# Expert results added straight to the output by an indirect transfer per tile, in place of a store, a gather and an addition

## The diff under test

Rows become 260 values wide (ROW): the last four hold the token's number, written once into YA, and NOWHERE in slots without a token. With that each tile of rows, once loaded, carries the addresses of its own results. The residual H is stored to the output first. In the loop, each tile's result goes by an indirect transfer with an addition (compute_op=add) from res to the output's rows; addresses out of bounds are skipped. RS, the gathers, VectorE's addition and the final stores are gone. A row buffer and a result buffer are written again only after the tile's transfer has landed (placed), rows are loaded four tiles ahead instead of six, and ScalarE's loop is written out instead of being a loop on the device.

```diff
@@ -1406,6 +1406,8 @@
 SLOT_TILES = 64
 assert T + EXPERTS - 1 < SLOT_TILES
 GONE = -3e38
+ROW = E + 4
+NOWHERE = 1 << 20
 
 
 def projection(nc, g, O, OQ, os, b_proj):
@@ -1516,7 +1518,7 @@
         wd = w[:, 2 * EC * HIDDEN:].rearrange("p (c n) -> p c n", c=HC)
         Y, yT, hT = sb("Y", [P, TB, E]), sb("yT", [P, 2, EC, S], F16), sb("hT", [P, 2, HC, S], F16)
         gate, h = sb("gate", [P, 2, S]), sb("h", [P, 2, S])
-        zero = sb("zero", [P, 16, E])
+        zero = sb("zero", [P, 16, ROW])
         sem = lambda n: g.sem("f_" + n)
         normed, turned, y_hi, y_lo, up_done, silu_done, h_ready, h_hi, h_lo, down_done, added = (
             sem(n) for n in ("normed", "turned", "y_hi", "y_lo", "up_done", "silu_done", "h_ready",
@@ -1527,14 +1529,15 @@
 
         @block.sync
         def _(sp):
-            sp.wait_ge(zero_made, 1)
+            sp.wait_ge(zero_made, 2)
             for n in range(SLOT_TILES // 16):
                 sp.dma_start(YS[n * 16:(n + 1) * 16].rearrange("a p e -> p a e"), zero[:]).then_inc(zeroed, 16)
             sp.wait_ge(zeroed, SLOT_TILES)
 
         @block.gpsimd
         def _(pool):
-            nc.gpsimd.memset(zero[:], 0.0).then_inc(zero_made, 1)
+            nc.gpsimd.memset(zero[:, :, 0:E], 0.0).then_inc(zero_made, 1)
+            nc.gpsimd.memset(zero[:, :, E:].bitcast(I32), NOWHERE).then_inc(zero_made, 1)
 
         @block.tensor
         def _(pe):
@@ -1918,7 +1921,7 @@
 
 
 
-UNROLL, LEAD = 8, 6
+UNROLL, LEAD = 8, 4
 
 
 def choose_experts(nc, g, YA, chosen, router_wT, router_b):
@@ -1943,12 +1946,13 @@
 
         @block.gpsimd
         def _(pool):
+            nc.gpsimd.iota(YA[:, :, E:ROW].bitcast(I32), pattern=[[P, T], [0, ROW - E]], base=0, channel_multiplier=1)
             nc.gpsimd.iota(left[:], pattern=[[-1, EXPERTS]], base=EXPERTS, channel_multiplier=0).then_inc(left_ready, 1)
             with pool.Fori(0, B // 2) as n:
                 for half in range(2):
                     b = n * 2 + half
                     pool.wait_ge(normed, b * TB + TB)
-                    nc.gpsimd.tensor_copy(YA[:, bass.ds(b * TB, TB), :], Y[:, half]).then_inc(kept, 1)
+                    nc.gpsimd.tensor_copy(YA[:, bass.ds(b * TB, TB), 0:E], Y[:, half]).then_inc(kept, 1)
 
         @block.tensor
         def _(pe):
@@ -2117,22 +2121,22 @@
             v.tensor_copy(b1s[:], g.PS[0:EH, 5, 0:SLOT_TILES])
 
 
-def expert_tiles(nc, g, out, YA, YS, RS, slots, tile_expert, b1s, W12):
+def expert_tiles(nc, g, out, YA, YS, slots, tile_expert, b1s, W12):
 
 
 
     with ExitStack() as c:
         sb = lambda n, s, d=F32: c.enter_context(nc.sbuf_tensor("e_" + n, s, d))
-        y, w = sb("y", [P, UNROLL, E]), sb("w", [P, UNROLL, EC * EH + E])
+        y, w = sb("y", [P, UNROLL, ROW]), sb("w", [P, UNROLL, EC * EH + E])
         yT, hT, res = sb("yT", [P, 2, EC, P]), sb("hT", [P, 2, P]), sb("res", [P, UNROLL, E])
         sem = lambda n: g.sem("e_" + n)
         scattered, ones_made, turned, copied, h_done, h_ready, y_done, res_ready = (sem(n) for n in (
             "scattered", "ones_made", "turned", "copied", "h_done", "h_ready", "y_done", "res_ready"))
-        added, written, cleared = sem("added"), sem("written"), sem("cleared")
+        written, cleared = sem("written"), sem("cleared")
 
         w_in = [sem(f"w_in{j}") for j in range(UNROLL)]
-        y_in, stored = ({j: sem(f"{n}{j}") for j in range(0, UNROLL, 2)} for n in ("y_in", "stored"))
-        gathered = [sem(f"gathered{b}") for b in range(B)]
+        y_in = {j: sem(f"y_in{j}") for j in range(0, UNROLL, 2)}
+        placed = [sem(f"placed{j}") for j in range(UNROLL)]
         block = c.enter_context(nc.Block())
         BODIES = SLOT_TILES // UNROLL
         two_tiles = lambda ap, s: ap[bass.ds(s, 2)].rearrange("a p e -> p a e")
@@ -2150,13 +2154,12 @@
                 sp.wait_ge(y_done, s + 1)
                 sp.dma_start(w[:, j], W12[bass.ds(e, 1)].rearrange("a p n -> (a p) n")).then_inc(w_in[j], 16)
 
+            o = out.rearrange("b (t p) e -> b p t e", p=P)
+            for b in range(B):
+                sp.dma_start(o[b], g.H[:, b * TB:(b + 1) * TB, :]).then_inc(written, 16)
             with sp.Fori(0, BODIES) as i:
                 for j in range(UNROLL):
                     load(i * UNROLL + j, j)
-            o = out.rearrange("b (t p) e -> b p t e", p=P)
-            for b in range(B):
-                sp.wait_ge(added, b + 1)
-                sp.dma_start(o[b], YA[:, b * TB:(b + 1) * TB, :]).then_inc(written, 16)
             sp.wait_ge(written, 16 * B)
 
         @block.gpsimd
@@ -2165,13 +2168,16 @@
             for t in range(T):
                 nc.gpsimd.indirect_dma_start(out=rows, out_offset=bass.IndirectOffsetOnAxis(ap=slots[:, t:t + 1], axis=0),
                                              in_=YA[:, t, :], in_offset=None).then_inc(scattered, 16)
-            for j in range(0, UNROLL, 2):
-                pool.wait_ge(stored[j], 16 * BODIES + 16)
-            rows = RS.rearrange("a p e -> (a p) e")
-            for t in range(T):
-                nc.gpsimd.indirect_dma_start(out=YA[:, t, :], out_offset=None, in_=rows,
-                                             in_offset=bass.IndirectOffsetOnAxis(ap=slots[:, t:t + 1], axis=0)
-                                             ).then_inc(gathered[t // TB], 16)
+            pool.wait_ge(written, 16 * B)
+            rows = out.rearrange("b s e -> (b s) e")
+            for s in range(SLOT_TILES):
+                j = s % UNROLL
+                pool.wait_ge(res_ready, s + 3)
+                nc.gpsimd.indirect_dma_start(out=rows, out_offset=bass.IndirectOffsetOnAxis(ap=y[:, j, E:E + 1].bitcast(I32), axis=0),
+                                             in_=res[:, j, :], in_offset=None, bounds_check=B * S - 1, oob_is_err=False,
+                                             compute_op=ALU.add).then_inc(placed[j], 16)
+            for j in range(UNROLL):
+                pool.wait_ge(placed[j], 16 * BODIES)
 
         @block.tensor
         def _(pe):
@@ -2219,37 +2225,33 @@
         @block.scalar
         def _(act):
             act.sem_inc(res_ready, 2)
-            for j in range(0, UNROLL, 2):
-                act.sem_inc(stored[j], 16)
-
             def result(i, s, j):
                 act.wait_ge(y_done, s + UNROLL + 1)
-                if j % 2 == 0:
-                    act.wait_ge(stored[j], i * 16 + 16)
+                if i:
+                    act.wait_ge(placed[j], i * 16)
                 nc.scalar.activation(res[:, j], g.PS[:, 4 + j % 2, 0:E], ACT.Relu).then_inc(res_ready, 1)
 
-            def load(s, j):
+            def load(i, s, j):
                 act.wait_ge(y_done, s + 2)
+                if i:
+                    act.wait_ge(placed[j], i * 16)
+                    act.wait_ge(placed[j + 1], i * 16)
                 act.dma_start(y[:, j:j + 2], two_tiles(YS, s)).then_inc(y_in[j], 16)
-
-            def store(s, j):
-                act.wait_ge(res_ready, s + 4)
-                act.dma_start(two_tiles(RS, s), res[:, j:j + 2]).then_inc(stored[j], 16)
 
             act.wait_ge(scattered, 16 * T)
             for s in range(0, LEAD, 2):
-                load(s, s)
+                load(0, s, s)
 
             def body(i, more):
                 for j in range(0, UNROLL, 2):
                     s = i * UNROLL + j
                     if more or j + LEAD < UNROLL:
-                        load(s + LEAD, (j + LEAD) % UNROLL)
+                        load(i + (j + LEAD) // UNROLL, s + LEAD, (j + LEAD) % UNROLL)
                     result(i, s, j)
                     result(i, s + 1, j + 1)
-                    store(s, j)
-
-            bodies(act, body)
+
+            for i in range(BODIES):
+                body(i, i + 1 < BODIES)
 
         @block.vector
         def _(dve):
@@ -2284,21 +2286,17 @@
                         relu(s + 1, (j + 1) % UNROLL)
 
             bodies(dve, body)
-            for b in range(B):
-                dve.wait_ge(gathered[b], 16 * TB)
-                ts = slice(b * TB, (b + 1) * TB)
-                nc.vector.tensor_tensor(YA[:, ts], YA[:, ts], g.H[:, ts], ALU.add).then_inc(added, 1)
-
-
-def routed_experts(nc, g, out, YS, RS, router_wT, router_b, W12, b1):
+
+
+def routed_experts(nc, g, out, YS, router_wT, router_b, W12, b1):
 
     with ExitStack() as c:
         sb = lambda n, s, d=F32: c.enter_context(nc.sbuf_tensor(n, s, d))
-        YA, chosen = sb("YA", [P, T, E]), sb("chosen", [P, EXPERTS, T], BF16)
+        YA, chosen = sb("YA", [P, T, ROW]), sb("chosen", [P, EXPERTS, T], BF16)
         slots, tile_expert, b1s = sb("slots", [P, T], I32), sb("tile_expert", [1, SLOT_TILES], I32), sb("b1s", [EH, SLOT_TILES])
         choose_experts(nc, g, YA, chosen, router_wT, router_b)
         slots_by_expert(nc, g, chosen, slots, tile_expert, b1s, b1)
-        expert_tiles(nc, g, out, YA, YS, RS, slots, tile_expert, b1s, W12)
+        expert_tiles(nc, g, out, YA, YS, slots, tile_expert, b1s, W12)
 
 
```

(4 more changed lines are left out.)

## The program it belongs to

```python
def _L1_ffn_ref(x, router_w, router_b, weights1, bias1, weights2, bias2):
    x_flat = x.reshape(-1, d)                      # 4096 x 256
    logits = x_flat @ router_w.T + router_b        # 32 experts
    routed_idx = jnp.argmax(logits, axis=-1)

    def expert_mlp(w1, b1, w2, b2):                # 256 -> 64 -> 256
        h = jax.nn.relu(x_flat @ w1 + b1)
        return jax.nn.relu(h @ w2 + b2)
    y_all = jax.vmap(expert_mlp)(weights1, bias1, weights2, bias2)
    return y_all[routed_idx, jnp.arange(n)].reshape(b, k, d)

h = h + _L1_ffn_ref(_layernorm(h, axis=-1), ...)
```

## The kernel as it stood

| | before |
|---|---|
| median time of 3 runs | 1852.98 us (1852.2 to 1854.75) |
| the profiled execution | 1863.75 us, span 1862.0 us |
| mean granted TensorE clock | 0.752 of full speed |
| busy PE / DVE / ACT / POOL | 1196.3 / 1366.9 / 698.2 / 490.3 us |
| moved by DMA | 103.64 MB |

### One profiled run, no edit

One profiled execution on the slowest core, in us unless ns is written; L12 is line 12 of the kernel. 1 busy time (PEld: TensorE's weight loads), 2 busy tenths in 40 slices (PEclk: granted clock), 3 DMA queues, 4 the chain that ended last, 5 costly groups with the idle time before them and its releaser, 6 DMA issues. The chain is left out here.

```text
span 1862.0 us, 28447 instructions
## 1 busy us (share of the span) xinstructions
PE 1196.3 (64%) x7337; PEld 667.6 (36%) x7380; DVE 1366.9 (73%) x2307; ACT 698.2 (37%) x1703; POOL 490.3 (26%) x585
## 2 busy tenths in 40 slices
PE   0005655577775999947898980469968887812760
PEld 0004444122221333324555640235534555702650
DVE  4797999788886999968888838967766676451542
ACT  0012332799997000013676790434423322200220
POOL 5351221233332000023565674100001010124006
PEclk9997676555555555578999995779988899556995
DMA  4444000111110111122222210050000000014875
GB/s 66 47 71 60 23 29 29 41 34 34 34 34 31 41 45 45 39 93 54 64 66 57 65 37 3 0 181 0 0 1 1 0 0 0 2 59 138 284 247 175
DMA packets 98271, 103.64 MB, mean 56 GB/s; under 512 B 12952, under 2 KB 94232, under 8 KB 98208
## 3 DMA queue, kind: packets, MB, share of 16 engines
q1 hardware_dynamic: 76192, 73.51, 14.4%
q0 software_dynamic: 4608, 12.59, 3.3%
q10 hardware_dynamic: 17408, 16.78, 2.7%
HBM read 68.10 MB, written 34.73 MB: 55 GB/s over the span
## 5 line engine op out<-in xcount | busy, mean ns | idle before, releaser
L875 DVE TENSOR_REDUCE neg_max<-PS 128x256 f32 (+3 forms) x512 | 385.8, 820 | 33.1 <-PE PS L808 30.9
L1320 DVE TENSOR_REDUCE m_q_max<-PS 128x4 f32<-128x512 f32 (+2 forms) x192 | 195.4, 1044 | 39.1 <-PE PS L1047 33.7
L908 ACT ACTIVATE PS<-PS,neg_max 128x384 f32<-128x384 f32 (+2 forms) x384 | 213.1, 559 | 3.1 <-DVE neg_max L875 0.3
L1292 ACT ACTIVATE m_probs<-PS 128x512 int8<-128x512 f32 (+1 forms) x352 | 174.7, 569 | 76.9 <-PE PS L1047 73.6
L1182 POOL CAST m_steps<-m_probs 128x2048 bf16<-128x2048 int8 (+3 forms) x128 | 157.0, 1253 | 121.9 <-ACT m_probs L1292 120.9
L804 PE MATMUL PS<-sa_qk 32*128 32x384 bf16 (+3 forms) x512 | 114.4, 443 | 67.3 <-ACT PS L908 58.7
L1040 PE MATMUL PS<-mq_other,mq_own 128*128 128x256 bf16 (+3 forms) x505 | 104.8, 311 | 44.4 <-DVE m_q_max L1320 33.4
L804 PE MATMUL PS<-sb_qk 32*128 32x256 bf16 (+3 forms) x512 | 114.2, 443 | 9.0 <-DMA sb_qk<-KT 6.5
L1040 PE MATMUL PS<-mk_other,mk_own 128*128 128x256 bf16 (+3 forms) x485 | 109.0, 298 | 10.7 <-ACT m_probs L1292 5.1
L920 POOL TENSOR_TENSOR sa_narrow<-sa_narrow 128x256 f32<-128x256 f32 (+2 forms) x192 | 69.2, 360 | 171.5 <-ACT sa_narrow L902 143.0
L808 PE MATMUL PS<-mask_k,ident 128*128 128x128 bf16 x512 | 101.2, 301 | 0.0
(11 more groups left out here) (410 smaller groups left out, 2583.3 us busy)
## 6 DMA issues: line engine op xcount, KB each, us to landing
e_w<-in_L_ffn_weights SPq DMA_DIRECT2D x64, 192.0 KB, 4.1
YS<-f_zero SPq DMA_DIRECT2D x4, 2048.0 KB, 15.3
e_y<-YS ACTq DMA_DIRECT2D x32, 256.0 KB, 4.9
RS<-e_res ACTq DMA_DIRECT2D x32, 256.0 KB, 4.2
sa_qk<-QT SPq DMA_DIRECT2D x32, 128.0 KB, 2.0
sa_qk<-KT SPq DMA_DIRECT2D x32, 128.0 KB, 2.1
sb_qk<-QT SPq DMA_DIRECT2D x32, 128.0 KB, 2.1
sb_qk<-KT SPq DMA_DIRECT2D x32, 128.0 KB, 2.1
```

Source lines behind the costliest of these rows:

```text
L875: nc.vector.tensor_reduce(out[:, t, bass.ds(b * HG + hg, 1), h:h + 2].rearrange("p g h -> p (g h)"), g.PS[:, 2 * (u % SETS):2 * (u % SETS) ...
L908: last = nc.scalar.activation(bank, bank, ACT.Exp, bias=at(out), accum_out=at(sums))
L1292: nc.scalar.activation(key_tile(probs, h, t)[:, heads[0]:heads[-1] + 1], g.PS[:, WEIGHED + at % 3, 0:len(heads) * w].rearrange("p (n c) -> ...
L1320: v.tensor_reduce(out=q_max[:, half, t, hg * HG + heads[0]:hg * HG + heads[-1] + 1], in_=banks.rearrange("p b (n c) -> p b n c", c=w) if p ...
```

## Measured

The kernel needs nearly the same time, 0.3% more.

| | before | changed |
|---|---|---|
| median time, 17 runs each | 1857.23 us (1852.2 to 1862.38) | 1863.31 us (1858.35 to 1866.91) |
| ratio to before | | 1.003, 95% interval 1.0019 to 1.0041 |
| the profiled execution | 1863.75 us, span 1862.0 us | 1858.35 us, span 1856.6 us |
| busy POOL | 490.3 us | 556.4 us |
| moved by DMA | 103.64 MB | 95.63 MB |

The change makes the kernel 4 to 8 us slower, where 30 us less were forecast. The two profiled executions stand the other way round: that of the kernel before was slower than all of its 17 timed ones, that of the changed kernel the fastest of its 17. Of the 5.4 us between them 4.6 lie ahead of the feed-forward stage, where nothing was changed: it starts at 1212.1 us in the one and at 1207.4 us in the other. From the first scatter to the end they take 199.2 and 197.9 us, so a stage of 200 us was rebuilt and its length hardly moved.

The account below looks back on a forecast made before the run. The prediction took the ring of row buffers, reloaded only after their tile is added, as the new limit. Minus 54 us removed, plus 19 on the loop, plus 5 for the tail gave minus 30: 1823 us, range 1800 to 1862.

Parts of the forecast that it names:

- the 120 us of the forecast: Expert loop over 64 tiles: forecast at 1.9 us a tile, 120 us in all, 19 us more than before.
- What the removal is worth: Behind the last tile: the store's landing, 32 gathers, the addition and the output's last store go, 54 us less.
- The tail: After the loop: one issue and one landing of an adding transfer, put at 5 us.
- The residual stored under the scatters costs nothing: During the 32 scatters, with DMA 40% busy: storing the output's 4 MB residual there was counted as nothing.
- The price of one issue: GpSimd in the loop: at least 0.96 + 0.30 us per indirect transfer as in the scatters, 81 us for 64.
- One round of the ring serves eight tiles: Row buffers in the loop, reloaded only once their tile is added: one round of 15 us for eight tiles, 1.9 us each.
- The transfers bound the loop: Loop before, 1763 to 1782 us: DMA engines 97% busy, TensorE 15.2 of 19 us, so transfers bound it more.
- The other side: Adding transfer holds GpSimd or DMA engines over 2.4 us a tile: loop 160 us, kernel 1865 us; slower given 0.2.

## Review

### Why the prediction was wrong

Forecast was 1823 us, 30 us faster, in a range of 1800 to 1862 us. Measured were 1863.31 us, outside of it, and 1.003 times the time before (1.0019 to 1.0041): slightly slower, where a clear gain was forecast.

**Main cause.** The change takes away 54 us behind the loop and makes the loop about as much longer. From the first tile on TensorE to the end of the last issue it takes 147 to 150 us in two profiles, where the loop before took 101 us to its last result. Two costs of the adding transfer make it so. Its issue holds GpSimd for 1.56 us plus 0.30 us until the next, a floor of 119 us for 64 tiles; and its landing has to be waited for before a row buffer is loaded again, which leaves GpSimd 23 to 26 us of gaps. With the addition replaced by overwriting the kernel took 1839.5 us; with sixteen buffers instead of eight for rows and results, and rows loaded six tiles ahead instead of four, 1838.5 us; with both, 1804.9 us. So the addition and the short ring together carry 58 us, twice the gain that had been forecast. Either edit alone brings the loop, from the first tile to the end of the last issue, near the 120 us of the forecast: 123.6 us with overwriting, 124.8 us with sixteen buffers. Neither of the two steps below explains the 147 us by itself.

**What the removal is worth: right.** Gathers, addition and last stores were put at 54 us, and they are gone whole. The tail, one issue and its landing, was put at 5 us and took 7.6, of which 6.1 behind the issue.

**The residual stored under the scatters costs nothing: right.** The DMA share rises from 0.40 to 0.69 in those 44 us, and the first tile starts 44.9 us after the first scatter, 44.8 before, though the scatters themselves land later (median 4.3 us instead of 2.4).

**The price of one issue: the step that failed first.** It was taken from the scatters, 0.96 + 0.30 us, with the words "at least", and 81 us in all "inside the old loop" made GpSimd no limit. Measured are 1.56 + 0.30 us, and a loop of 119 us at best. The kernel that overwrites keeps indices, bounds check and sizes, and its issue takes 0.98 us: the addition alone adds 0.57 us an issue, 36 us in all. It also makes the landing later, 4.1 instead of 3.3 us in the median, and no run parts the two. With sixteen buffers GpSimd issues every 1.86 us without a gap, which shows this floor bare. The Trainium skill, page "DMA: Bandwidth & Descriptors", section "SWDGE vs HWDGE vs iDMA", says that an accumulating transfer can be issued from GpSimd only, and that there software computes the descriptors; the trace agrees as far as it goes, since the extra cost shows as busy time of GpSimd (99.6 us over the 64 issues, 63.1 us with overwriting).

**One round of the ring serves eight tiles: the second step that failed.** The round itself was well sized, 15 us forecast and 14.2 measured between the adding transfers of tiles 19 and 25. But it serves six tiles, not eight. TensorE's program transposes tile s + 2 before it makes the result of tile s, so the result of tile 24 waited for the rows of tile 26, whose buffer was free only when tile 19 had landed. That makes 2.4 us a tile instead of 1.9. TensorE's clock adds to the round: having sat idle for 3.4 us before the rows of tile 26, it ran the next 3.4 us at a granted clock of 0.51, the lower of its two levels (1.2 GHz). From those transposes to the result it took 2.4 us, where a tile 9 us earlier, at a granted clock of 1.00, took 1.3. With the order changed so that a pair is finished ahead of the next pair's rows, the kernel took 1853.7 us and the gaps fell from 22.9 to 17.0 us, a smaller fall than a round of eight tiles would give. The timeline then shows ScalarE's queue, in order as well, holding finished results behind the wait for a landing (8.4 us for four tiles). That a ring of eight works like a shorter one is shown by the gain; how the remaining gaps divide between the two orders is argued from one round each. Nearly all of the gaps lie ahead of the last 18 issues. In those, whose tiles hold hardly a token, the landing takes 2.7 us in the median, and GpSimd's own pace of 1.86 us is nearly reached.

**The transfers bound the loop: not the changed one.** The reading of the loop before rested on 19 us in which the DMA engines were 97% busy; from 1712 to 1808 us they were 85% busy, so that the transfers bound it is not shown. In the changed loop they are 82 to 83% busy up to 1790 us. With sixteen buffers they are fully busy, loads land in 4.3 instead of 3.3 us, and GpSimd's issues still follow each other without a gap. DMA contention as what sets the pace falls with that; what it adds to a landing still lengthens the round of a short ring. The Trainium skill, page "DMA: Bandwidth & Descriptors", section "Issuing engines are not separate DMA queues", says that transfers started by different engines interleave on the same 16 DMA engines; that ScalarE's loads and GpSimd's transfers both land later once they follow each other more closely (4.3 and 5.0 us instead of 3.3 and 4.1) agrees with it.

**The other side.** The prediction named it: if the adding transfer holds GpSimd or the DMA engines for over 2.4 us a tile, the loop takes 160 us and the kernel 1865 us. The time came out near that, but by luck and not by this way: neither is held so long, as GpSimd needs 1.86 us a tile and the queue of its transfers takes 23% of the DMA engines over the loop. The sum is loose too: 64 tiles of 2.4 us are 154 us and not 160, and the loop took 147 to 150. It is the wait for the ring that brings the first two thirds of the loop to 2.3 to 2.5 us a tile. Issue price and ring round had been weighed one by one, the price as a small constant inside the round; they had to be weighed together: with neither, the loop takes 91 us, with one of the two 124 or 125, with both 147 to 150.

**The rest.** Of the 40 us between 1823 and 1863 us, 28 to 31 are the loop with its tail (153.0 and 156.5 us in the two profiles instead of 125), and 4 the median of before itself, 1857.23 us in 17 runs where the first three had 1852.98. The rest, 5 to 8 us, is not settled. The kernel before with rows of 260 values took 1860.8 us beside 1858.3 us, ratio 1.0016 (1.0002 to 1.003), so the width of the rows may be a part of it, though its profile shows the last stage unchanged (199.4 against 199.2 us), and the stages from the zero fill to the first scatter as well (450.7 us in both; 451.2 and 452.0 in the changed kernel). The stages ahead of the zero fill, which are the same in both kernels, end up to 6 us apart from profile to profile (1206.5 to 1212.1 us), and the loop itself spans 139.4 us in one profile and 142.9 in another, so no single profile can settle it.

### What to carry to other kernels

Before a transfer with an addition is put into a loop, price its issue on GpSimd by itself and multiply by its count: 64 issues of 1.86 us were a floor above the whole loop that they went into. When a buffer is freed by a landing instead of by an engine, count the round in tiles by following every in-order queue: a step of work ahead on TensorE, or a load ahead of a result in ScalarE's queue, takes buffers off the ring. Two such limits hide each other: here lifting either alone gave 24 or 25 us, and lifting both gave 58. The kernel that overwrites leaves out the residual, so of these only the sixteen buffers are a gain to keep: 1838.5 us, 1.1% under the kernel before.

### What the runs showed of the hardware

An indirect transfer of 128 rows of 1 KB took GpSimd 0.98 us to issue when it overwrites and 1.55 us when it adds, with the same indices and bounds check. It also loads the DMA engines more: from 1709 to 1857 us, which holds all 64 transfers, the queue of GpSimd took these shares of the 16 engines, first in the changed kernel, then with overwriting (packets, MB, share).

```profile
q0 software_dynamic: 9216, 4.23, 23.1%
```

```profile
q0 software_dynamic: 3072, 4.21, 8.1%
```

For the same bytes it is 3.0 times the packets and 2.9 times the engines' time. The 64 tiles hold 8,192 slots and 4,096 of them a token, so half of the rows are skipped by the bounds check (4.2 MB are moved, half of 8.4). The issue doesn't get cheaper by it: over the 64 tiles it took 1.55 us at least and 1.62 us at most. From 1815 us on, the changed kernel still makes 18 of its 64 issues, and they move 0.05 MB in all: their tiles hold hardly a token, and at 1.86 us each they take 33 us of the loop.
